# Additive attention over 32 batches: one stream of chunks in place of eight rounds of four batches

### Which function is being tuned?

```python
    x = x + _L0_xattn_ref(_layernorm(x, axis=-1), mask_BxS_ff1, ctx_1024, mask_BxS2_ik0, ...)

        txt_proj = jnp.einsum('btd,de->bte', textual_features, Ws)
        feat_proj = jnp.einsum('bfd,de->bfe', features, W)
        h = jnp.tanh(txt_proj[:, None, :, :] + feat_proj[:, :, None, :] + b[None, None, :, :][..., 0, :])
        rho = jnp.einsum('bftd,d->bft', h, w[:, 0])
        qm = q_masks.astype(jnp.float32)
        rho = rho + (1.0 - qm)[:, None, :] * NEG
        att = jax.nn.softmax(rho, axis=-1)
        txt_h = jnp.einsum('bft,btd->bfd', att, textual_features)
        w_s = jnp.tanh(jnp.einsum('bfd,od->bfo', txt_h, Wcw) + bcw)
        b_s = jnp.tanh(jnp.einsum('bfd,od->bfo', txt_h, Wcb) + bcb)
        return w_s * features + b_s
```

### What does the change do?

The hardware loops go; the program is written out for all 32 batches. `steps` now runs over all 256 chunks and takes steps counted from a batch's first chunk, so that stages may have a negative step, which places them among the chunks of earlier batches. Statistics of four batches are taken 24 chunks ahead, the inverse deviation of four at once, normalising is 11 ahead, the turn 9 ahead, its copies 8 ahead, the projections 7 ahead, their copies 5 ahead. The endings keep their distances. `xn` has eight buffers in place of four, the second copy of the turned text (`ctxT` of the lane) is dropped, and the projections read the kept one.

```diff
-        def steps(chunk_of, ends):
-            for t in range(LANES * NCH + 1 + max(step for step, _ in ends)):
-                if t < LANES * NCH:
+        def steps(chunk_of, stages):
+            first, last = min(0, *(step for step, _ in stages)), max(step for step, _ in stages)
+            for t in range(first, B * NCH + last):
+                if 0 <= t < B * NCH:
                     chunk_of(*divmod(t, NCH))
-                for step, stage in ends:
-                    l, rest = divmod(t - NCH - step, NCH)
-                    if rest == 0 and 0 <= l < LANES:
-                        stage(l)
+                for step, stage in stages:
+                    b, rest = divmod(t - step, NCH)
+                    if rest == 0 and 0 <= b < B:
+                        stage(b % LANES, b, b // LANES + 1)
...
@@ tensor
-                with pe.Fori(0, ITERS) as i:
...
+                def turn(l, b, n):
+                    if b >= LANES:
+                        pe.wait_ge(x_done[l], n - 1)
+                    pe.wait_ge(xn_ready[l], n)
+                    pe.wait_ge(ctx_loaded[l], 16 * n)
+                    nc.tensor.transpose(ps[:, 2 * l, 0:128], xn[b % (2 * LANES)][:, :], k["ident"][:, :])
+                    nc.tensor.transpose(ps[:, 2 * l, 128:128 + S2], ctl[l][:, :], k["ident"][0:S2, 0:S2]).then_inc(turned[l], 1)
...
-                    steps(dots, ((8, spread_gates),))
+                steps(dots, ((-9, turn), (-7, project), (NCH + 8, spread_gates)))
@@ vector
-                with dve.Fori(0, ITERS) as i:
...
+                def statistics(l, b, n):
+                    if l == 0:
+                        for j in range(b, b + LANES):
+                            nc.vector.bn_stats(stat[:, j, :], k["x"][:, j, :]).then_inc(stats, 1)
+                        dve.wait_ge(stats, b + LANES)
+                        for j in range(b, b + LANES):
+                            last = nc.vector.bn_aggr(mv[:, j, :], stat[:, j, :])
+                        last.then_inc(moments, 1)
...
-                    steps(sums, ((3, mask), (3, largest), (4, less_largest), (6, weight), (7, gather), (7, divide),
-                                 (12, copy_gates), (12, update), (13, add_to_stream)))
+                steps(sums, ((-24, statistics), (-11, normalise), (NCH + 3, mask), (NCH + 3, largest), (NCH + 4, less_largest),
+                             (NCH + 6, weight), (NCH + 7, gather), (NCH + 7, divide), (NCH + 12, copy_gates), (NCH + 12, update),
+                             (NCH + 13, add_to_stream)))
@@ scalar
-                with act.Fori(0, ITERS) as i:
...
-                        nc.scalar.copy(cols(k["ctxT"], i * LANES + l), ps[:, 2 * l, 128:128 + S2])
-                        nc.scalar.copy(ctxT[l][:, :], ps[:, 2 * l, 128:128 + S2]).then_inc(turn_copied[l], 1)
...
+                    nc.scalar.copy(k["ctxT"][:, b, :], ps[:, 2 * l, 128:128 + S2]).then_inc(turn_copied[l], 1)
...
-                    steps(tanhs, ((4, exponent), (7, gate)))
+                steps(tanhs, ((-8, turn_copy), (-5, project_copy), (NCH + 4, exponent), (NCH + 7, gate)))
@@ gpsimd
-                with pool.Fori(0, ITERS) as i:
...
+                steps(sums, ((-20, inverse_deviation), (0, lambda l, b, n: None)))
```

More of the change, by code:

```diff
@@ L265, in additive_attention @@
         m = Buffers(nc, ctx, "p1")
-        stat, mv, ve, rstd = m.lanes("stat", [128, 6]), m.lanes("mv", [128, 2]), m.lanes("ve", [128, 1]), m.lanes("rstd", [128, 1])
-        xn, xnT = m.lanes("xn", [128, 128]), m.lanes("xnT", [128, 128])
-        ctl, ctxT = m.lanes("ctl", [S2, 128]), m.lanes("ctxT", [128, S2])
+        stat, mv, ve, rstd = m.sb("stat", [128, B, 6]), m.sb("mv", [128, B, 2]), m.sb("ve", [128, B]), m.sb("rstd", [128, B])
+        xn, xnT = m.lanes("xn", [128, 128], n=2 * LANES), m.lanes("xnT", [128, 128])
+        ctl = m.lanes("ctl", [S2, 128])
         featT, proj = m.lanes("featT", [128, 128]), m.lanes("proj", [128, S2])
@@ L275, in additive_attention @@
         passed = m.sem("passed")
-        ctx_loaded, ctx_free = m.sems("ctx_loaded"), m.sems("ctx_free")
-        stats, moments, var_eps, rstd_ready, xn_ready = (m.sems(n) for n in ("stats", "moments", "var_eps", "rstd", "xn"))
+        ctx_loaded = m.sems("ctx_loaded")
+        stats, moments, var_eps, rstd_ready = (m.sem(n) for n in ("stats", "moments", "var_eps", "rstd"))
+        xn_ready = m.sems("xn")
         turned, turn_copied, projected, proj_copied = (m.sems(n) for n in ("turned", "turn_copied", "projected", "proj_copied"))
@@ L312, in _ @@
             def _(sp):
[L313 to L318, removed]
+                for b in range(B):
+                    l, n = b % LANES, b // LANES + 1
+                    if b >= LANES:
+                        sp.wait_ge(turned[l], n - 1)
+                    sp.dma_start(ctl[l][:, :], a["ctx_1024"][b:b + 1, :, :].rearrange("b s d -> (b s) d")).then_inc(ctx_loaded[l], 16)
             @block.tensor
@@ new lines, in turn, with project @@
+                def turn(l, b, n):
+                    if b >= LANES:
+                        pe.wait_ge(x_done[l], n - 1)
[3 more added lines that the diff above has]
+                    nc.tensor.transpose(ps[:, 2 * l, 128:128 + S2], ctl[l][:, :], k["ident"][0:S2, 0:S2]).then_inc(turned[l], 1)
+                def project(l, b, n):
+                    pe.wait_ge(turn_copied[l], n)
+                    nc.tensor.matmul(ps[:, 2 * l, 0:128], k["L0_W"][:, :], xnT[l][:, :], start=True, stop=True)
+                    for j, w in enumerate(("L0_Ws", "Wcw", "Wcb")):
+                        last = nc.tensor.matmul(ps[:, 2 * l, 128 + j * S2:128 + (j + 1) * S2], k[w][:, :], k["ctxT"][:, b, :],
+                                                start=True, stop=True)
+                    last.then_inc(projected[l], 1)
@@ new lines, in dots @@
+                def dots(b, c):
+                    l, n = b % LANES, b // LANES + 1
+                    pe.wait_ge(tanhed, b * NCH + c + 1)
+                    for kk in range(4):
+                        last = nc.tensor.matmul(ps[32 * kk:32 * kk + 32, 2 * l + 1, 0:Q * S2], k["wpad"][:, 31 - c:63 - c],
+                                                ring[c % RING][:, :, kk, :], start=(c == 0), stop=(c == NCH - 1))
+                    if c == NCH - 1:
+                        last.then_inc(rho_ready[l], 1)
+                        pe.wait_ge(rho_ready[l], n)
+                        pe.sem_inc(dotted, 1)
+                    else:
+                        last.then_inc(dotted, 1)
@@ L363, in _, with spread_gates @@
+                def spread_gates(l, b, n):
+                    pe.wait_ge(gates[l], n)
+                    for q in range(Q):
+                        last = nc.tensor.matmul(ps[:, 2 * l, 0:2], spread[:, q, :], g[l][:, :, q], start=(q == 0), stop=(q == Q - 1))
+                    last.then_inc(spread_ps[l], 1)
+                steps(dots, ((-9, turn), (-7, project), (NCH + 8, spread_gates)))
             @block.vector
             def _(dve):
[L365 to L368, removed]
@@ L369, in _ @@
                 dve.sem_inc(dotted, RING)
-                with dve.Fori(0, ITERS) as i:
[L371 to L422, removed]
-                    def copy_gates(l):
-                        dve.wait_ge(spread_ps[l], u1)
-                        nc.vector.tensor_copy(gt[l][:, :], ps[:, 2 * l, 0:2]).then_inc(spread_copied[l], 1)
-                    def update(l):
-                        dve.wait_ge(spread_copied[l], u2)
-                        nc.vector.tensor_scalar(ps[:, 2 * l, 0:128], xn[l][:, :], gt[l][:, 0:1], gt[l][:, 1:2], ALU.mult, ALU.add
-                                                ).then_inc(updated[l], 1)
-                    def add_to_stream(l):
-                        dve.wait_ge(updated[l], u1)
-                        nc.vector.tensor_tensor(cols(k["x"], i * LANES + l), cols(k["x"], i * LANES + l), ps[:, 2 * l, 0:128],
-                                                ALU.add).then_inc(x_done[l], 1)
-                    steps(sums, ((3, mask), (3, largest), (4, less_largest), (6, weight), (7, gather), (7, divide),
-                                 (12, copy_gates), (12, update), (13, add_to_stream)))
@@ new lines, in statistics, with normalise @@
+                def statistics(l, b, n):
[6 more added lines that the diff above has]
+                        last.then_inc(moments, 1)
+                def normalise(l, b, n):
+                    dve.wait_ge(rstd_ready, n)
+                    nc.vector.tensor_scalar(xn[b % (2 * LANES)][:, :], k["x"][:, b, :], mv[:, b, 0:1], rstd[:, b:b + 1],
+                                            ALU.subtract, ALU.mult).then_inc(xn_ready[l], 1)
@@ new lines, in sums @@
+                def sums(b, c):
+                    l, n = b % LANES, b // LANES + 1
+                    if c == 0:
+                        dve.wait_ge(proj_copied[l], n)
+                    dve.wait_ge(dotted, b * NCH + c + 1)
```

(123 more changed lines are left out.)

### Where does the old version spend its time?

The page is one execution under the profiler, slowest core; times in us unless marked ns, Lnnn a source line. Parts: engine busy times, 40 slices in busy tenths (PEclk is TensorE's granted clock), DMA queues, the critical chain, the costliest instruction groups (busy, mean ns, idle before and its releaser), DMA issues. The chain is left out here.

```text
span 6078.8 us, 164755 instructions
## 1 busy us (share of the span) xinstructions
PE 4948.0 (81%) x61363; PEld 3112.6 (51%) x61363; DVE 4734.2 (78%) x9229; ACT 3930.7 (65%) x11573; POOL 2713.4 (45%) x1990
## 2 busy tenths in 40 slices
PE   3665899989988998899899989997954946888875
PEld 2222455555555555555555555554743735555543
DVE  3777899689968996899689969996778745888864
ACT  3775788578857885788578848884432513777751
POOL 4766344344434443444344434443000034999960
PEclk8777999999999999999999999998986967999987
DMA  1000444334424442444244424441000021000000
GB/s 48 2 2 1 111 119 116 83 102 118 118 77 106 116 116 78 107 118 115 75 109 117 118 69 116 118 117 44 1 28 1 0 44 37 0 0 0 0 0 14
DMA packets 304540, 404.56 MB, mean 67 GB/s; under 512 B 95343, under 2 KB 124229, under 8 KB 304070
## 3 DMA queue, kind: packets, MB, share of 16 engines
q1 hardware_dynamic: 302022, 397.05, 24.8%
q0 software_dynamic: 2304, 4.74, 0.2%
HBM read 33.54 MB, written 9.47 MB: 7 GB/s over the span
## 5 line engine op out<-in xcount | busy, mean ns | idle before, releaser
L1241 POOL TENSOR_TENSOR p_sq<-p_qn,p_tabB 128x512 f32<-128x512 f32 x768 | 1359.6, 1790 | 1697.5 <-DVE p_qn L939 1697.5
L1146 ACT ACTIVATE ps<-ps,p_nm 128x64 f32<-128x64 f32 x3072 | 892.0, 296 | 237.2 <-DVE p_nm L957 236.5
L726 PE MATMUL ps<-p_wqkv,p_zT 128*128 128x512 f32 x1536 | 766.5, 622 | 167.7 <-DVE k_z L975 165.1
L1146 ACT ACTIVATION_READ_ACCUMULATOR ps<-ps,p_nm 128x1 f32 x3072 | 663.3, 216 | 0.0
L917 DVE TENSOR_REDUCE p_ss<-p_sq 128x16 f32<-128x1024 f32 x384 | 467.4, 1217 | 58.2 <-ACT p_sq L1124 36.6
L952 DVE TENSOR_TENSOR p_rope<-p_rope,p_sq 128x1024 f32<-128x1024 f32 x384 | 471.2, 1227 | 37.3 <-POOL p_sq L1241 9.7
L939 DVE TENSOR_TENSOR p_qn<-ps,p_rn 128x1024 f32<-128x1024 f32 x384 | 468.1, 1219 | 25.1 <-issue 24.5
L726 PEld LDWEIGHTS ps<-p_wqkv,p_zT 128*128 128x128 f32 x1536 | 265.4, 193 | 433.7 <-issue 428.1
L945 DVE TENSOR_TENSOR p_rope<-p_qn,p_tabA 128x1024 f32<-128x1024 f32 x384 | 470.4, 1225 | 13.1
L1120 ACT COPY p_vx<-ps 128x512 f32<-128x512 f32 x768 | 461.6, 601 | 29.0 <-PE ps L732 24.6
L740 PE MATMUL ps<-k_ident,p_rope 128*128 128x128 f32 x3072 | 420.7, 281 | 66.9 <-DVE p_rope L952 42.8
(11 more groups left out here) (436 smaller groups left out, 10591.4 us busy)
## 6 DMA issues: line engine op xcount, KB each, us to landing
p_vwin<-p_vx SPq DMA_DIRECT2D x2304, 128.0 KB
p_vwin<-p_vx SPq DMA_DIRECT2D x768, 64.0 KB
p_wqkv<-in_L_ffn_Wqkv_dram SPq DMA_DIRECT2D x18, 512.0 KB
p_fz<-k_z SPq DMA_DIRECT2D x48, 127.0 KB
p_wo<-in_L_ffn_Wo_dram SPq DMA_DIRECT2D x6, 512.0 KB
p_sorted_x<-p_unused SPq DMA_DIRECT2D x10, 258.0 KB
p_xg<-p_sorted_x SPq DMA_DIRECT2D x10, 258.0 KB, 3.1
k_moe_w<-in_L_ffn_W_dram SPq DMA_DIRECT2D x1, 2048.0 KB
```

The lines of the kernel that those rows point to most:

```text
L726: last = nc.tensor.matmul(ps[:, 2 * l + j, :], zT[p][:, :], wqkv[:, j, h, :], start=True, stop=True)
L1146: last = nc.scalar.activation(own, own, ACT.Exp, bias=nm[l][:, one], accum_out=den[l][:, one])
L1241: last = nc.gpsimd.tensor_tensor(out[:, :, :, half * H2:(half + 1) * H2], qn[l][:, :, :, (1 - half) * H2:(2 - half) * H2], bc(tabB[:, :, h ...
```

### What were the times without the change?

| what | value |
|---|---|
| time, median of three | 6066.46 us |
| profiled execution, its own time | 6080.59 us |
| its span in the trace | 6078.8 us |
| VectorE busy over the span | 4734.2 us (78%) |
| ScalarE busy | 3930.7 us (65%) |
| GpSimd busy | 2713.4 us (45%) |
| TensorE matmul busy | 4948.0 us (81%) |
| GpSimd's sums of chunks (line 497), 512 of them | 341.4 us busy, mean 706 ns |
| ScalarE's tanh (line 459), 256 | 308.7 us busy, mean 1228 ns |
| VectorE's sums (line 392), 512 | 212.5 us busy, mean 469 ns |
| TensorE's contractions (line 346), 2048 | 225.7 us busy |

### Did it help?

The kernel now needs 1.1% less time.

The stream took 6001.63 us (5998.61 to 6008.96), beside 6069.51 us for the kernel before in the same runs: a ratio of 0.9887 (95% interval 0.987 to 0.9904), about 68 us less. 5944 us was forecast, so the change is faster, by 55% of the forecast gain (67.9 of 122.5 us), and its time lies above the range that was given, 5924 to 5976 us.

What follows compares the result with a forecast made beforehand. The prediction took VectorE to set the first stage's pace at 11.45 us a batch, just above GpSimd's 10.67. From 6066.5 us it took 147 for seven seams and added 25: 5944 us, range 5924 to 5976.

Steps and rivals of the forecast that it cites:

- The seam: Between rounds of four batches, about 21 us without steady GpSimd sums; dropping seven of these was to save 147 us.
- The give-back: Normalising and other stages now between chunks make VectorE lead at 11.45 us a batch, above GpSimd's 10.67: 25 us more.
- The upper estimate: Case of frequent stalls of one engine on another in the first stage: 12.4 us a batch, 5974 us in all.
- The 25 us: Time added over 32 batches, 0.78 us each, because VectorE at 11.45 us a batch is slower than GpSimd at 10.67.
- The rival that was named: Each batch's turn and projection drain the four-deep ring, 5.9 us paid 32 times: 6106 us; given little, slower 0.02.
- The half microsecond a batch: ScalarE may wait about this long for the turn, which TensorE does right after a chunk's contraction.

### Why was the prediction right in its direction and too high in its gain?

**The main cause.** The stream is faster because the seven gaps between rounds are gone, and it gives part of that back because normalising (VectorE's tensor_scalar, SBUF to SBUF), moved among the chunks, waits for GpSimd. The numbers that show the loss: with normalising rewritten as a scalar_tensor_tensor that takes one input from SBUF and the other from PSUM, at the same steps among the chunks and with one small copy a batch added, its instances all took 0.35 us, the stage fell from 429.4 to 371.2 us, and the kernel took 0.9823 of the time before in place of 0.9887. With that second input moved back to SBUF and nothing else changed, instances of up to 5.9 us came back and the ratio was 0.9936. The loss is 58 us by the profiled stage, one execution each, and 39 us by the ratios of the timed runs; the two differ in part by scatter behind the stage, given below.

**The seam: right.** The forecast read about 21 us of each 64 us round as lost between GpSimd's last sum of a round and its steady pace in the next, 7 x 21 = 147 us in all. The stage before was 491.0 us, and 32 batches at GpSimd's 10.67 us are 341.4 us; the difference, 149.6 us, is the gaps and the first filling. In the stream they don't appear: GpSimd's longest wait there, once the sums had begun, was 3.7 us.

**The give-back: the step that failed.** The forecast put the stream at 11.45 us a batch with VectorE's busy time as the pace, 25 us more than GpSimd's own pace over 32 batches. Measured were 13.42 us a batch, 429.4 - 341.4 = 88 us more. It charged normalising at the 0.35 us it had in the gap, where GpSimd was at no sums; among the chunks the 32 instances took 48 us more in all (59.2 us in place of 11.1). The upper estimate, 12.4 us a batch for engines that stall on each other, gave 5974 us and was still too low. The runs split the 88 us: 58.2 us go when normalising no longer waits, and 29.8 us stay.

**The 25 us came out near the 29.8 us partly by luck.** Without the wait the middle 28 batches ran at 11.56 us, (442.17 - 118.53) / 28 from gate to gate, which is close to 11.45. But VectorE was not the pace. Seventeen of the 28 batches took 10.7 us, GpSimd's own pace. The remaining eleven, eight of them 13.2 us, are those in which TensorE's clock was granted at 1.2 GHz during the projections (0.50 from 284.1 to 290.8 us, for one) and ScalarE waited 0.7 to 2.6 us for them. Of the 29.8 us, 20.6 us are GpSimd's waits for a free tile, and 8.6 us are its seven inverse deviations that stand between sums. Neither is a term of the forecast.

**How seven instances cost so much.** While VectorE waits, its half of the chunk isn't summed, so ScalarE's tanh and TensorE's contraction stop and no tile comes free. GpSimd goes on until the ring of four is full, and only then does VectorE get in. GpSimd's waits for a free tile came to 73.3 us in the stream, against 20.6 us with normalising free. Seven batches took about 16.2 us and the batch after each about 13.6 us: 7 x (16.2 - 11.56) + 7 x (13.64 - 11.56) = 47 us. The other batches came to some 12.4 us, about 0.9 us above the pace without the wait, where 11 us are left of the 58. Most of their normalising took 0.72 us or a little more, twice its plain 0.35 us.

**TensorE's clock.** It was granted 0.75 from 100 to 450 us in the stream and 0.88 in the same stretch with the one-input form. At the lower of the two levels (1.2 GHz in place of 2.4) a chunk's eight contractions took 1.26 us instead of 0.73 us. TensorE idled 5.26 us behind the long instruction that began at 166.53 us; the clock was 0.50 from 174 to 186 us, and the next contractions took 1.25 us. In the batch after each of the seven long waits the clock was at 1.2 GHz during the projections, and ScalarE waited 2.3 us for them. So these rows point to the clock for a part of the 58 us; that it costs time of its own is argued from them, not shown.

**The rival that was named** (turn and projection drain the ring in every batch, 5.9 us each, 530 us for the stage) did not come at that size: 17 of 28 batches without the wait show no drain at all. In a smaller form it did. In the eleven with the lower clock the late projection held up ScalarE, and eight of them were 2.5 us longer. A deeper ring didn't help: with normalising free, a ring of eight instead of four changed the ratio from 0.9823 to 0.9824. The half microsecond a batch that ScalarE was expected to wait for the turn was 5.0 us in ten waits once the stream ran (80 to 520 us); for the projection it waited 37.1 us.

**Stage and whole.** The stage shrank 61.6 us, the profiled span 71.6 us, the timed median 67.9 us. The time from GpSimd's last sum to the end of the span, which the change doesn't touch, was between 5488 and 5508 us over the six profiles, so single spans differ by up to 20 us that belong to nobody's change. In units of the stage, 369 us were forecast (491 - 147 + 25) and 371.2 us were measured without the wait; the timed runs of that kernel stood at 5956 us, still 12 us above 5944 us.

**How long the wait lasts.** All 27 instances above 5 us, in three kernels, ended with GpSimd's run of sums: 172.56 and 172.48 us in the stream, 121.16 and 121.08 us with the deeper ring. The Trainium skill, page "SBUF — State Buffer", section "Who interferes with whom", states that a VectorE instruction in a two-port mode contends with GpSimd for a shared port pair, that one with two SBUF inputs does so with a GpSimd instruction that reads SBUF, as these sums do, that one with at most one SBUF input outside those modes doesn't, and that tensor_scalar can enter a two-port mode. The longest instances of the three forms run here fit this: 6.04 us for tensor_scalar, 5.92 us with two SBUF inputs and 0.35 us with one. That tensor_scalar was in such a mode no run shows. The same section has the second to issue blocked until the first one finishes its instruction. Four instances of 0.8 us in the stream fit that, done 0.08 us after one sum. The seven long ones don't: GpSimd finished about nine instructions of 0.667 us, each issued without a break, before VectorE's went on, and the measurement decides. By the length of one sum VectorE's waits would have come to at most 32 x 0.67 = 21 us, not 48.

### What carries over to other kernels?

Before moving an instruction off a seam and in among another engine's work, ask what that engine was doing where its duration was measured; 0.35 us beside an idle GpSimd was up to 6.03 us beside a busy one. A wait inside an instruction is booked as busy time: compare min, median and max of one line in the two traces, and lay its end against the other engine's timeline. If VectorE must work beside a GpSimd that seldom pauses, use a form that was not held here: one SBUF input with the second operand in PSUM (0.35 us), or tensor_scalar with its output in PSUM (0.41 us). The plain tensor_scalar from SBUF to SBUF was held. A deeper buffer between the two engines can make it worse (ratio 0.9924 at eight tiles, 0.9887 at four). And a forecast by busy shares can meet the number and miss the pace: look at single batches, not only at their mean.

### What did the runs show of the hardware that was not expected?

- VectorE's wait for GpSimd can last until GpSimd's run of sums has a break, over many instructions of GpSimd's: 6.03 us at a ring of four tiles, 10.82 us at eight, with sums of 0.667 us. It doesn't always: four instances of the stream ended after one more sum (0.81 us), in the midst of a run of 10.68 us.
- GpSimd itself hardly noticed: its sums had a median of 707 ns in the stream, 714 ns with the one-input form, 706 ns in the kernel before.
- VectorE's sums over one SBUF and one PSUM operand never contended: 441 to 477 ns in the stream, 464 to 478 before. Nor did tensor_scalar from SBUF to PSUM: 412 to 418 ns in the stream, 412 to 416 with the one-input form.
